# One written order of work for an attention-and-experts kernel, with row 0's attention placed ahead of its experts

## The chip, the cores and the metric

The kernel runs on one core of one Trainium2 chip. The metric is device microseconds of that core for one launch. Five engines work side by side, each through its own list of instructions in order: TensorE (PE in the rows; its weight loads are PEld), VectorE (DVE), ScalarE (ACT), GpSimd (POOL) and SyncE (SP, which here only issues DMAs). They meet at semaphores.

## The reference

All in fp32, for 16 rows (batch entries) of 1024 tokens with 256 channels:

```python
xn = _layernorm(x)                                   # no scale, no offset
# attention, one head of 256, causal
scores = einsum('bqe,bke->bqk', xn @ Wq, xn @ Wk) / sqrt(256)
attn = softmax(where(tril, scores, -inf)) @ (xn @ Wv)
# 16 experts of 64 hidden values, the best 4 of each token
p = sigmoid(xn @ expert_sel.T)
sel_val, sel_index = top_k(p, 4);  sel_val = sel_val / clip(sum(sel_val), 1e-9) * route_scale
values_all = einsum('bteh,ehv->btev', relu(einsum('btd,edh->bteh', xn, keys)), values)
out = x + attn + sum over the 4 chosen of values_all * sel_val
```

## The kernel before, in words

**Arithmetic.** Each fp32 operand of a matmul is split into a high part (rounded to fp32r by ScalarE) and a low part (operand minus high part, by VectorE), and a product is three matmuls: high by high, high by low, low by high (`three`, L751; L840 to L844 in `down`). So whatever TensorE writes goes to ScalarE (`..._hi`), then to VectorE (`..._lo`), and only then can TensorE use it as an operand.

**Pieces of work.** The whole order is made of these, and the text uses their letters, with the row and the number of the piece where needed:
- `T` (4 in a row): transposes of the normalised tokens of 256 tokens, from `xp` into a bank of the ring; from there to `xt_hi`, `xt_lo`.
- `V` (8): values and expert logits of 128 tokens, six matmuls of 272 columns, to `v_hi`, `e_logit`, `v_lo`. It needs the `T` of its tokens.
- `Q` (4): queries (times the product of Wq and Wk), six matmuls of 512 columns, to `q_hi`, `q_lo`.
- `S` (8): scores of 128 queries against all keys up to them, into `ps_s`; VectorE masks them (L628) and takes the maximum (L630), ScalarE takes the exponential into `prob` (L512, called `E` in the new order).
- `PT`: transposes of `prob`, up to four tiles of 128 in a bank of the ring, to `pt_hi`, `pt_lo`. Queries 4 to 7 have two of them.
- `A` (8): attention output of 128 queries, 3 matmuls for each tile of keys, into `ps_pv`; VectorE adds it to `xres` (L614, L621).
- `U` (16, "units"): first expert matmuls, 256 tokens by 256 hidden values, 12 matmuls into `ps_u`; VectorE applies relu and the gates (`gated`, L595, `hid`), ScalarE rounds (`h_hi`; `H` in the new order), VectorE subtracts (`h_lo`, L603; `L` in the new order).
- `D` (16): the second expert matmuls of a unit, 12 into `ps_acc`. Four units fill it; then VectorE adds it to `xres` (L610), before the next `D` may start.
- `C`: choice of the four experts on VectorE (L645 to L663); `G`: one transpose of the gates (L792), copied to `gate_t` (L567; `GL` in the new order), written to DRAM, and read back in eight DMAs that repeat each gate over 64 partitions (`gates`, in four blocks).
- `M`, `N`: layer norm of the row after next on VectorE (L540 to L549, and L556 per pair of token tiles).

**Staging.** While row r has its attention and experts, row r+1 has its `T`, `V`, `C`, `Q`, `G`, and row r+2 its loads, `M` and `N`. Each engine runs one body per row (`period`). Attention of a row lies between its first nine units; the rest of the units (the tail) lies between the `Q`s of the next row.

**What sets the order.** Tables of jobs (L42 to L44, L62, L68) name after which `S`, `U` or `D` a `T` or `V` comes, and each of the four engines walks them in its own loop. On TensorE, step i of the eight is `S` i, `U` i, `D` i-1, `A` i-1, `PT` i, with the jobs of the tables between. Two rules tie the pieces together: a job may take its bank of the ring when the job that had it before has its low part (L763, L764), and `PT`, `T`, `V` take two banks in turn. The last lines of a row and the first of the next are, on TensorE, `U` 15, `D` 14, `D` 15, and then:

```python
                up(q, 0)

                pe.wait_ge(ring_free, q.at(N1, N0 - AFTER_Q1))
                for i in range(NT):
                    scores(q, i)
```

**The start.** Row 0 has its `T`, `V`, `C`, `Q` and `G` alone, with the weights being split beside them (GpSimd makes the low parts, L430 and L445). Then `U` 0, `S` 0, `U` 1, `T` of row 1, and the rest of row 0. The weights are loaded into the space of `gates`, so the DMAs that fill `gates` also wait until they are split.

## Time and profile before

| | us |
|---|---|
| median of three runs | 1505.57 (1505.53 to 1505.66) |
| the profiled execution's own time | 1505.19 |
| its span in the trace | 1503.4 |
| TensorE busy | 1448.7 (96%) |
| VectorE busy | 992.3 (66%) |
| ScalarE busy | 478.7 (32%) |
| granted TensorE clock, mean | 0.994 of full |

The span is what the trace covers; the execution's own time is 1.79 us longer. A matmul row gives its start and a modelled length that overlaps the next one's start, so the pace of TensorE is read from the distance between starts. The trace shows fifteen spans of a row that are alike, 91.75 us each where all is staged, and a start of some 50 us that is not.

### The profile page before, as it was taken

How to read it: one execution, taken by the hardware profiler on the slowest of the kernel's cores; microseconds unless marked ns; L12 is line 12 of the kernel's file. 1: busy time of each engine (PE TensorE's matmuls, PEld its weight loads, DVE VectorE, ACT ScalarE, POOL GpSimd, SP SyncE). 2: the span in 40 equal slices, each digit the busy share in tenths (PEclk: the TensorE clock that was granted, in tenths of full speed). 3: DMA queues.
4: the chain of work that ended last, by engine and by line, in shares of the span. 5: the costliest groups of instructions: out<-in, count | busy, mean ns of one | idle time of the engine just before them, and what ended most of it. 6: DMA issues, size and time to landing. Idle time of an engine off the chain costs nothing.

```text
span 1503.4 us, 27427 instructions
## 1 busy us (share of the span) xinstructions
PE 1448.7 (96%) x11032; PEld 1404.1 (93%) x11032; DVE 992.3 (66%) x2482; ACT 478.7 (32%) x1096; POOL 44.7 (3%) x42
## 2 busy tenths in 40 slices
...
GB/s 167 140 22 107 85 52 141 15 125 67 74 125 9 142 49 97 104 22 161 17 108 91 29 157 23 113 80 59 134 15 122 70 83 116 14 136 23 104 60 22
DMA packets 124045, 123.28 MB, mean 82 GB/s; under 512 B 4880, under 2 KB 123664, under 8 KB 123920
## 3 DMA queue, kind: packets, MB, share of 16 engines
...
q14 instruction: 37, 0.30, 0.1%
...
## 4 chain that ended last, share of the span: by engine, by line
PE 82%; DVE 11%; ACT 3%; issue 2%; DMA 1%; SPq 0%; DVEq 0%
PE ps_acc L840 7%; PE ps_u L757 7%; PE ps_u L756 7%; PE ps_u L755 7%; PE ps_acc L842 6%; PE ps_acc L844 6%; PE ps_s L755 5%; PE ps_s L757 5%; PE ps_s L756 5%; PE ps_pv L757 5%; PE ps_pv L756 5%; PE ps_pv L755 5%; PE ps_ring L777 4%; PE ps_ring L755 3%; DVE hid L595 3%; PE ps_ring L757 3%
## 5 line engine op out<-in xcount | busy, mean ns | idle before, releaser
L840 PE MATMUL ps_acc<-dn_hi,h_hi 128*128 128x256 f32 x1024 | 296.1, 289 | 17.7 <-DVE h_lo L603 11.8
L755 PE MATMUL ps_u<-xt_hi,up_hi 128*128 128x256 f32 x1024 | 291.7, 285 | 0.0
L842 PE MATMUL ps_acc<-dn_lo,h_hi 128*128 128x256 f32 x1024 | 289.5, 283 | 0.0
L844 PE MATMUL ps_acc<-dn_hi,h_lo 128*128 128x256 f32 x1024 | 289.5, 283 | 0.0
L757 PE MATMUL ps_u<-xt_hi,up_lo 128*128 128x256 f32 x1024 | 289.4, 283 | 0.0
L756 PE MATMUL ps_u<-xt_lo,up_hi 128*128 128x256 f32 x1024 | 289.4, 283 | 0.0
L456 ACT ACTIVATE h_hi<-hid 128x512 fp32r<-128x512 f32 x256 | 161.1, 629 | 387.7 <-DVE hid L595 385.4
L603 DVE TENSOR_TENSOR h_lo<-hid,h_hi 128x512 fp32r<-128x512 f32 x256 | 176.8, 691 | 121.4 <-ACT h_hi L456 117.3
L840 PEld LDWEIGHTS ps_acc<-dn_hi,h_hi 128*128 128x128 f32 x1024 | 195.9, 191 | 23.7 <-DVE h_lo L603 15.1
L595 DVE SCALAR_TENSOR_TENSOR hid<-ps_u,gates 128x512 f32<-128x512 f32 x256 | 176.2, 688 | 59.7 <-PE ps_u L757 50.2
L755 PEld LDWEIGHTS ps_u<-xt_hi,up_hi 128*128 128x128 f32 x1024 | 195.5, 191 | 4.4
L756 PEld LDWEIGHTS ps_u<-xt_lo,up_hi 128*128 128x128 f32 x1024 | 195.7, 191 | 2.8
L842 PEld LDWEIGHTS ps_acc<-dn_lo,h_hi 128*128 128x128 f32 x1024 | 196.2, 192 | 0.0
L844 PEld LDWEIGHTS ps_acc<-dn_hi,h_lo 128*128 128x128 f32 x1024 | 196.0, 191 | 0.0
L757 PEld LDWEIGHTS ps_u<-xt_hi,up_lo 128*128 128x128 f32 x1024 | 195.6, 191 | 0.0
L757 PE MATMUL ps_pv<-v_hi,pt_lo 128*128 128x256 f32 x576 | 163.0, 283 | 0.0
L756 PE MATMUL ps_pv<-v_lo,pt_hi 128*128 128x256 f32 x576 | 163.0, 283 | 0.0
L755 PE MATMUL ps_pv<-v_hi,pt_hi 128*128 128x256 f32 x576 | 162.9, 283 | 0.0
L456 ACT ACTIVATE pt_hi<-ps_ring 128x512 fp32r<-128x512 f32 (+1 forms) x192 | 87.3, 490 | 202.2 <-PE ps_ring L777 202.0
L755 PE MATMUL ps_s<-xt_hi,q_hi 128*128 128x512 f32 (+4 forms) x384 | 141.0, 367 | 0.0
L512 ACT ACTIVATE prob<-ps_s,neg_max 128x128 f32<-128x128 f32 (+7 forms) x128 | 95.1, 743 | 124.0 <-DVE neg_max L630 121.8
L757 PE MATMUL ps_s<-xt_hi,q_lo 128*128 128x512 f32 (+4 forms) x384 | 131.6, 343 | 0.0
...
## 6 DMA issues: line engine op xcount, KB each, us to landing
gates<-gate_scratch SPq DMA_DIRECT2D x128, 512.0 KB, 12.6
...
```

The lines of the kernel that those rows point to most:

```text
L456: return nc.scalar.activation(to, of, ACT.Copy)
L512: nc.scalar.activation(prob[:, 0:n * banks].rearrange("p (a b) -> p a b", a=banks), ps_s[:, 0:banks, 0:n], ACT.Exp, bias=neg_max[:, i:i + ...
L595: nc.vector.scalar_tensor_tensor(out=hid[:, u % 2].rearrange("p a b -> p (a b)"), in0=ps_u[u % 2][:].rearrange("p a b -> p (a b)"), scalar ...
L603: nc.vector.tensor_tensor(h_lo[:, u % 2], hid[:, u % 2], h_hi[:, u % 2].bitcast(F32), ALU.subtract).then_inc(h_low, 1)
L755: nc.tensor.matmul(out_ap, s_hi, m_hi, start=(m == 0), stop=False)
L756: nc.tensor.matmul(out_ap, s_hi, m_lo, start=False, stop=False)
L757: ins = nc.tensor.matmul(out_ap, s_lo, m_hi, start=False, stop=(m == n - 1))
L777: ins = nc.tensor.transpose(bank[:, m * P:(m + 1) * P], prob[:, kt * P:(kt + 1) * P], ident[:])
L840: nc.tensor.matmul(ps_acc[:, t], hi, dn_hi[:, hc], start=first, stop=False, skip_group_check=True)
L842: nc.tensor.matmul(ps_acc[:, t], hi, dn_lo[:, hc], start=False, stop=False, skip_group_check=True)
L844: ins = nc.tensor.matmul(ps_acc[:, t], lo, dn_hi[:, hc], start=False, stop=final, skip_group_check=True)
```

## The change

One list, `WORK`, holds the pieces of all rows in one order, and every engine walks that list and does what is its own in each piece. What it holds is otherwise than before in these points:
- **From row to row.** `U` 0 of the next row (with its `H` and `L`) comes ahead of `D` 15. The units run one ahead of the steps: step i is `S` i, `U` i+1, `D` i, `A` i-1, `T` i, `PT` i. `V` 0, which followed `S` 1 directly, now follows `U` 2. `T` i comes behind `A` i-1 where it came behind `U`. `Q` 2 is placed between `D` 11 and `U` 13. `M` is cut in four pieces of two tiles, and two of the four `N` are done in the next row's steps 0 and 1.
- **Row 0.** After `Q` 2 and `G`, `S` 0 to `S` 4 with their `PT` and `A` come first, with `Q` 3, the layer norm of row 1, `T` 0, `T` 1 and `V` 0 between; the first `U` comes after `S` 5. From then on two units go with each of the steps 5 to 7. In the start the whole choice `C` comes ahead of the low parts of `Q` on VectorE.
- **Banks.** `G` uses `ps_pv` in place of a bank of the ring, with semaphores of its own. `Q` 0 and `Q` 1 of rows 1 to 15 use the two banks of the ring in turn, where they had the banks of `ps_s`.
- **Start.** GpSimd splits the second half of the expert weights only when the gates are chosen. The expert weights lie in the gate blocks 2 and 3, so that blocks 0 and 1 can be filled before they are split.

Counts and shapes of the instructions on TensorE, VectorE and ScalarE are what they were. The core of the diff:

```diff
@@ -39,129 +39,142 @@
 BIG = 3.0e38
 
 
-JOBS_AFTER_SCORES = {1: [("V", 0)], 2: [("V", 1)], 3: [("V", 2)], 4: [("V", 4)], 5: [("V", 6)]}
-JOBS_AFTER_UP = {0: [("T", 0)], 1: [("T", 1)], 2: [("T", 2)], 3: [("T", 3)], 4: [("V", 5)], 5: [("V", 7)]}
-JOBS_AFTER_DOWN = {3: [("V", 3)]}
-
-
...
+def units(r, u):
+
+    return [("U", r, u), ("H", r, u), ("L", r, u)]
+
+
+def turned(i, r):
+
+    return [("PT", r, i, j) for j in range(i // 4 + 1)]
+
+
+def before_first_gates():
+
+    p = 1
+    work = [("S", 0, 0), ("E", 0, 0), ("M", p, 0, 2), ("Q", 0, 3)] + turned(0, 0)
+    work += [("S", 0, 1), ("E", 0, 1), ("M", p, 2, 4), ("A", 0, 0)] + turned(1, 0)
+    work += [("S", 0, 2), ("E", 0, 2), ("M", p, 4, 8), ("A", 0, 1)] + turned(2, 0)
+    work += [("S", 0, 3), ("E", 0, 3), ("N", p, 0), ("A", 0, 2), ("T", p, 0)] + turned(3, 0)
+    work += [("S", 0, 4), ("E", 0, 4), ("N", p, 1), ("V", p, 0), ("A", 0, 3), ("T", p, 1)] + turned(4, 0)
+    return work
+
+
+def first_row():
+
+    p = 1
+    work = before_first_gates()
+    work += [("S", 0, 5), ("E", 0, 5), ("N", p, 2), ("V", p, 1), ("U", 0, 0), ("V", p, 2), ("H", 0, 0), ("L", 0, 0),
+             ("A", 0, 4)] + units(0, 1) + [("T", p, 2)] + turned(5, 0) + [("D", 0, 0)]
+    work += [("S", 0, 6), ("E", 0, 6), ("N", p, 3), ("V", p, 3), ("U", 0, 2), ("V", p, 4), ("H", 0, 2), ("L", 0, 2),
+             ("D", 0, 1), ("A", 0, 5)] + units(0, 3) + [("T", p, 3)] + turned(6, 0) + [("D", 0, 2)]
+    work += [("S", 0, 7), ("E", 0, 7), ("V", p, 5), ("U", 0, 4), ("V", p, 6), ("H", 0, 4), ("L", 0, 4),
+             ("D", 0, 3), ("A", 0, 6), ("U", 0, 5), ("V", p, 7), ("H", 0, 5), ("L", 0, 5)]
+    work += turned(7, 0) + [("D", 0, 4), ("C", p, 0)]
+    work += units(0, 6) + [("D", 0, 5), ("A", 0, 7), ("C", p, 1)]
+    work += units(0, 7) + [("D", 0, 6), ("Q", p, 0), ("C", p, 2)]
+    work += units(0, 8) + [("D", 0, 7), ("Q", p, 1), ("C", p, 3)]
+    work += units(0, 9) + [("G", p), ("GL", p), ("D", 0, 8)]
+    work += units(0, 10) + [("D", 0, 9), ("M", 2, 0, 2), ("Q", p, 2)]
+    work += units(0, 11) + [("D", 0, 10), ("M", 2, 2, 4)]
+    work += units(0, 12) + [("D", 0, 11), ("M", 2, 4, 6), ("Q", p, 3)]
+    work += units(0, 13) + [("D", 0, 12), ("M", 2, 6, 8)]
+    work += units(0, 14) + [("D", 0, 13), ("N", 2, 0)]
+    work += units(0, 15) + [("D", 0, 14), ("N", 2, 1)]
+    return work + units(p, 0) + [("D", 0, 15)]
+
+
+JOBS_BEFORE_UNIT = {3: [3], 4: [5], 5: [7]}
+JOBS_AFTER_UNIT = {1: [0], 2: [1], 3: [4], 4: [6]}
+JOBS_AFTER_DOWN = {2: [2]}
+NORM_STEP = {0: 2, 1: 3}
+CHOOSE_STEP = {5: [0], 6: [1, 2], 7: [3]}
+QUERY_AFTER_DOWN = {9: 0, 10: 1, 11: 2, 13: 3}
+STATS_AFTER_DOWN = {10: (0, 2), 11: (2, 4), 12: (4, 6), 13: (6, 8)}
+NORM_AFTER_DOWN = {13: 0, 14: 1}
+
+
+def later_row(r):
+
+    p, ahead = r + 1, r + 2
+    prep, work = p < NB, []
+
+    def jobs(table, i):
+        return [("V", p, t) for t in table.get(i, [])] if prep else []
+
     for i in range(NT):
+        work += [("S", r, i)] + jobs(JOBS_BEFORE_UNIT, i) + [("E", r, i)]
+        work += [("U", r, i + 1)] + jobs(JOBS_AFTER_UNIT, i) + [("H", r, i + 1), ("L", r, i + 1)]
+        work += [("D", r, i)] + jobs(JOBS_AFTER_DOWN, i)
+        if i:
+            work.append(("A", r, i - 1))
+        if prep and i in NORM_STEP:
+            work.append(("N", p, NORM_STEP[i]))
+        if prep and i < NBLK:
+            work.append(("T", p, i))
+        work += turned(i, r)
         if prep:
-            jobs += JOBS_AFTER_SCORES.get(i, []) + JOBS_AFTER_UP.get(i, []) + JOBS_AFTER_DOWN.get(i, [])
...
-CHOOSE_STEP = {6: 0, 7: 1}
-CHOOSE_UNIT = {8: 2, 9: 3}
-STATS_UNIT = {10: [0, 1, 2, 3], 11: [4, 5, 6, 7]}
-NORM_UNIT = {12: [0, 1], 13: [2, 3], 14: [4, 5], 15: [6, 7]}
-
-TAIL = [("U", 9), ("Q", 0), ("U", 10), ("Q", 1), ("G",), ("U", 11), ("Q", 2), ("U", 12), ("U", 13), ("Q", 3),
-        ("U", 14), ("U", 15)]
+            work += [("C", p, part) for part in CHOOSE_STEP.get(i, [])]
+    for u in range(NT + 1, NU):
+        work += units(r, u) + [("D", r, u - 1)]
+        if u == NT + 1:
+            work.append(("A", r, NT - 1))
+        if ahead < NB and u - 1 in STATS_AFTER_DOWN:
+            work.append(("M", ahead) + STATS_AFTER_DOWN[u - 1])
+        if ahead < NB and u - 1 in NORM_AFTER_DOWN:
+            work.append(("N", ahead, NORM_AFTER_DOWN[u - 1]))
+        if prep and u - 1 in QUERY_AFTER_DOWN:
+            work.append(("Q", p, QUERY_AFTER_DOWN[u - 1]))
+        if prep and u == 10:
+            work += [("G", p), ("GL", p)]
+    return work + (units(p, 0) if prep else []) + [("D", r, NU - 1)]
+
+
+START = [("X", 0), ("T", 0, 0), ("N", 0, 2), ("T", 0, 1), ("N", 0, 3), ("V", 0, 0), ("T", 0, 2), ("X", 1), ("V", 0, 1),
+         ("T", 0, 3), ("B", 0), ("V", 0, 2), ("XS",), ("V", 0, 3), ("V", 0, 4), ("B", 1), ("V", 0, 5), ("V", 0, 6),
+         ("V", 0, 7), ("C", 0, 0), ("C", 0, 1), ("C", 0, 2), ("C", 0, 3), ("GL", 0), ("B", 2), ("Q", 0, 0),
+         ("B", 3), ("Q", 0, 1), ("Q", 0, 2), ("G", 0)]
+WORK = START + first_row() + [piece for r in range(1, NB) for piece in later_row(r)]
...
+RING = [piece for piece in WORK if piece[0] in ("T", "V", "Q", "PT")]
+RING_NUMBER = {job: n for n, job in enumerate(RING)}
+
+
+def ring_bank(job):
+
+    n = RING_NUMBER[job]
+    return (2, 3, 0, 1)[n % 4] if job[1] == 0 and job[0] in "TVQ" else n % 2
+
+
+def ring_before():
+
+    before, at = {}, {}
+    for n, job in enumerate(RING):
+        before[job] = at.get(ring_bank(job))
+        at[ring_bank(job)] = n
+    return before
+
+
+RING_BEFORE = ring_before()
+
+
+def job_done(*job):
+
+    return RING_NUMBER[job] + 1
+
+
+UPDATES = [("attn",) + piece[1:] if piece[0] == "A" else ("moe", piece[1], piece[2] // UPB) for piece in WORK
+           if piece[0] == "A" or piece[0] == "D" and piece[2] % UPB == UPB - 1]
+
...
+        up_raw, dn_raw = (raw[:, n * HC * BLK:(n + 1) * HC * BLK] for n in (2, 3))
...
-            write_gates(start)
+            write_gates(0)
+            sp.wait_ge(w_lo, 2)
+            sp.wait_ge(a_full, DC)
+            sp.wait_ge(scratch_in, 16)
+            spread_gates(0)
+            spread_gates(1)
+            sp.wait_ge(experts_lo, 2)
+            spread_gates(2)
             sp.wait_ge(experts_lo, PIECES)
-            sp.wait_ge(scratch_in, 16)
-            for k in range(NBLK):
-                spread_gates(start, k)
...
+            spread_gates(3)
...
+            experts_low(0)
+            experts_low(1)
+            pool.wait_ge(gates_ready, 1)
+            experts_low(2)
+            experts_low(3)
+            for r in range(1, NB):
+                inverse_deviation(r, 0)
+                inverse_deviation(r, 1)
...
+            def ring(job):
+                kind, r, bank = job[0], job[1], ps_ring[ring_bank(job)]
+                if RING_BEFORE[job] is not None:
+                    pe.wait_ge(ring_free, RING_BEFORE[job] + 1)
...
-                else:
-                    pe.wait_ge(gates_ready, q.at(1, 2))
-                    ins = nc.tensor.transpose(bank[:, 0:P], gate_tok[:].rearrange("p e t -> p (e t)"),
-                                              ident[:])
+                                           xt_hi[:, r % 2, c, tok], xt_lo[:, r % 2, c, tok]) for c in range(DC)])
                 ins.then_inc(ring_full, 1)
 
-            def scores(q, i):
-                pe.wait_ge(exp_done, q.at(NT, 1 + i))
+            def turn_gates(r):
+                pe.wait_ge(gates_ready, r + 1)
+                if r:
+                    pe.wait_ge(x_updates, updated("attn", r - 1, NT - 1))
+                nc.tensor.transpose(ps_pv[:, 0:P], gate_tok[:].rearrange("p e t -> p (e t)"),
+                                    ident[:]).then_inc(gate_full, 1)
...
-                up(q, 0)
-
-                pe.wait_ge(ring_free, q.at(N1, N0 - AFTER_Q1))
-                for i in range(NT):
-                    scores(q, i)
-                    ring_all(JOBS_AFTER_SCORES, i)
-                    if i == 0:
-                        up(q, 1)
-                    elif i > 1:
-                        up(q, i)
-                    ring_all(JOBS_AFTER_UP, i)
-                    if i:
-                        down(q, i - 1)
-                    ring_all(JOBS_AFTER_DOWN, i)
-                    if i:
-                        attend(q, i - 1)
...
+            for step in WORK:
+                kind = step[0]
+                if kind == "X":
+                    query_key_matrix(step[1])
+                    if step[1] == 0:
+                        pe.wait_ge(ident_in, 16)
+                elif kind in ("T", "V", "Q", "PT"):
+                    ring(step)
+                elif kind == "S":
+                    scores(*step[1:])
+                elif kind == "U":
+                    up(*step[1:])
+                elif kind == "D":
+                    down(*step[1:])
+                elif kind == "A":
+                    attend(*step[1:])
+                elif kind == "G":
+                    turn_gates(step[1])
```

How that moves instructions, at three places. First TensorE where the start ends. Before (L755 to L757 are the three products, L792 is `G`, then `Q` 3 and the beginning of `U` 0):

```order
71 L757 MATMUL ps_ring<-xt_hi,a_lo 128x512
72 L792 MATMUL ps_ring<-ident,gate_tok 128x128
73 L755 MATMUL ps_ring<-xt_hi,a_hi 128x512
74 L756 MATMUL ps_ring<-xt_lo,a_hi 128x512
75 L757 MATMUL ps_ring<-xt_hi,a_lo 128x512
76 L755 MATMUL ps_ring<-xt_hi,a_hi 128x512
77 L756 MATMUL ps_ring<-xt_lo,a_hi 128x512
78 L757 MATMUL ps_ring<-xt_hi,a_lo 128x512
79 L755 MATMUL ps_u<-xt_hi,up_hi 128x256
```

After (L702 to L704 are the three products, L746 is `G`, L723 is a `PT`; the rows that follow the last are `S` 1):

```order
71 L704 MATMUL ps_ring0<-xt_hi,a_lo 128x512
72 L746 MATMUL ps_pv<-ident,gate_tok 128x128
73 L702 MATMUL ps_s<-xt_hi,q_hi 128x256
74 L703 MATMUL ps_s<-xt_lo,q_hi 128x256
75 L704 MATMUL ps_s<-xt_hi,q_lo 128x256
76 L702 MATMUL ps_s<-xt_hi,q_hi 128x256
77 L703 MATMUL ps_s<-xt_lo,q_hi 128x256
78 L704 MATMUL ps_s<-xt_hi,q_lo 128x256
79 L702 MATMUL ps_ring1<-xt_hi,a_hi 128x512
```

Scores of row 0 stand where the first expert matmuls stood.

Second, VectorE in step 5 of row 0 after the change (L625 is the maximum of `S` 5, L551 is `N` 2, L575 a low part, L589 the gated hidden values, L597 their low part):

```order
86 L625 TENSOR_REDUCE neg_max<-ps_s 128x1
87 L551 TENSOR_SCALAR xp<-xp,meanvar,rstd 128x256 [waits rstd_ready]
88 L551 TENSOR_SCALAR xp<-xp,meanvar,rstd 128x256
89 L575 TENSOR_TENSOR v_lo<-ps_ring,v_hi 128x256 [waits ring_hi]
90 L589 SCALAR_TENSOR_TENSOR hid<-ps_u,gates 128x512 [waits gates_in0,up_full]
91 L575 TENSOR_TENSOR v_lo<-ps_ring,v_hi 128x256 [waits ring_hi]
92 L597 TENSOR_TENSOR h_lo<-hid,h_hi 128x512 [waits h_high]
93 L608 RECIPROCAL row_inv<-row_sum 128x1 [waits exp_done]
94 L616 SCALAR_TENSOR_TENSOR xres<-ps_pv,row_inv,xres 128x256 [waits x_updates,xres_in2,pv_full,inv_ready]
95 L589 SCALAR_TENSOR_TENSOR hid<-ps_u,gates 128x512 [waits up_full]
96 L597 TENSOR_TENSOR h_lo<-hid,h_hi 128x512 [waits h_high]
97 L575 TENSOR_TENSOR xt_lo<-ps_ring,xt_hi 128x2x256 [waits ring_hi]
```

The low part of `T` 2 (the last row) stands behind both halves of `U` 1.

Third, VectorE where row 0 ends and row 1 begins. Before (L595 gated hidden values, L603 their low part, L556 `N`, L610 the experts' sum, L628 and L630 `S` 0):

```order
158 L595 SCALAR_TENSOR_TENSOR hid<-ps_u1,gates 128x512
159 L603 TENSOR_TENSOR h_lo<-hid,h_hi 128x512
160 L556 TENSOR_SCALAR xp<-xp,meanvar,rstd 128x256 x2
161 L610 TENSOR_TENSOR xres<-ps_acc,xres 128x512
162 L595 SCALAR_TENSOR_TENSOR hid<-ps_u0,gates 128x512
163 L628 TENSOR_TENSOR ps_s<-ps_s,mask 128x128
164 L630 TENSOR_REDUCE neg_max<-ps_s 128x1
165 L587 TENSOR_TENSOR xt_lo<-ps_ring0,xt_hi 128x2x256
166 L603 TENSOR_TENSOR h_lo<-hid,h_hi 128x512
```

After:

```order
165 L589 SCALAR_TENSOR_TENSOR hid<-ps_u1,gates 128x512
166 L597 TENSOR_TENSOR h_lo<-hid,h_hi 128x512
167 L551 TENSOR_SCALAR xp<-xp,meanvar,rstd 128x256 x2
168 L589 SCALAR_TENSOR_TENSOR hid<-ps_u0,gates 128x512
169 L597 TENSOR_TENSOR h_lo<-hid,h_hi 128x512
170 L604 TENSOR_TENSOR xres<-ps_acc,xres 128x512
171 L623 TENSOR_TENSOR ps_s<-ps_s,mask 128x128
172 L625 TENSOR_REDUCE neg_max<-ps_s 128x1
173 L589 SCALAR_TENSOR_TENSOR hid<-ps_u1,gates 128x512
```

Both halves of the next row's `U` 0 now stand ahead of the sum that takes `D` 15.

## Rows read from the trace of the kernel before

**Rows 1.** The page: span, and busy time of the engines.

```profile
span 1503.4 us, 27427 instructions
PE 1448.7 (96%) x11032; PEld 1404.1 (93%) x11032; DVE 992.3 (66%) x2482; ACT 478.7 (32%) x1096; POOL 44.7 (3%) x42
```

**Rows 2.** Waits of PE: total us, how often, the longest.

```profile
PE ps_acc L840 <- DVE h_lo L603: 11.8, 16, 0.7
PE ps_ring L755 <- DVE xt_lo L587: 9.6, 14, 0.7
...
PE ps_ring L792 <- DVE gate_tok L663: 6.7, 1, 6.7
PE ps_acc L840 <- DVE xres L610: 5.9, 14, 0.4
PE ps_ring L777 <- ACT prob L512: 5.8, 1, 5.8
```

**Rows 3.** Busy time in stretches; the last columns: granted clock, DMA share, GB/s.

```profile
50.00:60.00 10.00, 9.91 (x65) 9.95 (x66) 7.25 (x16) 4.27 (x14) 0.00 (x0) 0.78 1.09 200
...
181.75:273.50 91.75, 89.91 (x692) 87.31 (x691) 61.72 (x156) 29.51 (x68) 2.02 (x2) 1.00 0.32 82
```

**Rows 4.** Timeline of PE to 56 us: start, length, what, [idle before it].

```profile
33.83 0.45 PE L792 MATMUL ps_ring<-ident,gate_tok 128*128 128x128 f32 x1 [6.72 <-DVE gate_tok L663]
...
38.66 0.28 PE L756 MATMUL ps_s<-xt_lo,q_hi 128*128 128x256 f32 x1
38.78 0.28 PE L757 MATMUL ps_s<-xt_hi,q_lo 128*128 128x256 f32 x1
...
43.65 0.68 PE L770 MATMUL ps_ring<-ident,xp 128*128 128x128 f32 x4 [2.79 <-DVE xp L556]
50.09 0.45 PE L777 MATMUL ps_ring<-ident,prob 128*128 128x128 f32 x1 [5.75 <-ACT prob L512]
...
50.55 0.41 PE L756 MATMUL ps_s<-xt_lo,q_hi 128*128 128x256 f32 x1
50.76 0.41 PE L757 MATMUL ps_s<-xt_hi,q_lo 128*128 128x256 f32 x1
...
55.99 0.42 PE L755 MATMUL ps_s<-xt_hi,q_hi 128*128 128x384 f32 x1
```

**Rows 5.** Timeline of DVE: the choice, the gates and the first gated unit.

```profile
29.94 2.03 DVE L658 TENSOR_TENSOR chosen<-sel_prob,others 128x128 f32<-128x128 f32 x1
...
33.23 0.45 DVE L663 SCALAR_TENSOR_TENSOR gate_tok<-chosen,route_sb,gate_inv 128x128 f32<-128x128 f32 x1 [0.16 <-DVE gate_inv L662]
...
48.23 0.69 DVE L595 SCALAR_TENSOR_TENSOR hid<-ps_u,gates 128x512 f32<-128x512 f32 x1 [2.79 <-DMA gates<-gate_scratch]
```

**Rows 6.** Timeline of all engines at the end of row 3.

```profile
410.34 0.69 DVE L595 SCALAR_TENSOR_TENSOR hid<-ps_u,gates 128x512 f32<-128x512 f32 x1 [0.15 <-PE ps_u L757]
...
411.74 0.69 DVE L603 TENSOR_TENSOR h_lo<-hid,h_hi 128x512 fp32r<-128x512 f32 x1 [0.70 <-ACT h_hi L456]
...
412.48 0.39 PE L840 MATMUL ps_acc<-dn_hi,h_hi 128*128 128x256 f32 x1 [0.74 <-DVE h_lo L603]
```

**Rows 7.** Timeline of step 4 of row 3: a `V`'s matmul and low part, mask, maximum, exponential.

```profile
342.86 0.29 PE L755 MATMUL ps_ring<-wv_hi,xt_hi 128*128 128x272 f32 x1
...
344.30 0.42 DVE L587 TENSOR_TENSOR v_lo<-ps_ring,v_hi 128x256 fp32r<-128x256 f32 x1 [0.75 <-ACT e_logit L474]
...
347.08 0.30 DVE L628 TENSOR_TENSOR ps_s<-ps_s,mask 128x128 f32<-128x128 f32 x1 [0.43 <-PE ps_s L757]
347.41 0.82 DVE L630 TENSOR_REDUCE neg_max<-ps_s 128x1 f32<-128x640 f32 x1
...
348.27 0.80 ACT L512 ACTIVATE prob<-ps_s,neg_max 128x640 f32<-128x640 f32 x1
```

**Rows 8.** SP's issues of the gates, at the start and in row 3's tail.

```profile
36.25 18.40 SPq L359 DMA_DIRECT2D gates<-gate_scratch  x8
...
397.42 11.66 SPq L359 DMA_DIRECT2D gates<-gate_scratch  x6
```

572 lines of the change are left out of this document (210 added, 362 removed).

## The prediction

> **What bounds the kernel now.** I read the page first: TensorE is busy 1448.7 of 1503.4 us, VectorE 992.3, ScalarE 478.7 [rows 1]. The change leaves TensorE's instructions as many and as long as they are, so it can win only TensorE's idle time, 54.7 us, and what a low clock costs. Then TensorE's waits [rows 2]. After the start there are three kinds, each once in a row: `D` 15 waits for its own `h_lo` (11.8 us, 16 times, 0.74 each), `V` 0 for the low part of its `T` (9.6 us, 14 times, 0.69 each), `D` 12 for the sum of the experts (5.9 us, 14 times, 0.42 each). Together they are 27.3 us, and a staged row shows nothing else: 91.75 us of which TensorE is busy 89.91 [rows 3], and 0.74 + 0.69 + 0.42 = 1.85. Then the timeline of the start [rows 4]: TensorE stands for 6.72 us before `G`, 2.79 before `T` 0 of row 1, 5.75 before the first `PT`. The last one is the wait for the gates in DRAM: VectorE could gate the first unit only at 48.23 [rows 5], and the maximum of `S` 0 is behind it in its list.
>
> The low clock shows in the same rows: matmuls of 256 columns start 0.12 us apart at 38.66 (the level of 2.4 GHz) and 0.21 apart at 50.55 (1.2 GHz) [rows 4]. The mean grant from 50 to 60 us is 0.78 [rows 3]. Before 50.09 TensorE had stood for 5.75 us; the pause of 2.79 had not brought the clock down, since the four transposes after it take 0.68 us.
>
> **From row to row (rows 1 to 15, and the tail of row 0).** Three waits are given cover.
>
> `D` 15. The chain from a unit's last matmul to its `D` is 0.2 us to `hid`, then from 410.34 to 412.48, so about 2.3 us [rows 6]. Only `D` 14 (12 matmuls of 0.12, 1.43 us) covered it. Now `U` 0 of the next row lies there too, 2.86 us in all: 0.55 to spare. The last row has no next one and keeps its wait. Saved: 15 x 0.74 = 11.1.
>
> `V` 0. Between `T` 0 and `V` 0 now lie `PT` 0, `S` 1 (0.72) and `U` 2 (1.43), 2.3 us, where `PT` 0 and `S` 1 lay. I followed VectorE's list from `U` 12 on with row durations, each instruction starting some 0.08 us before the last one's printed end: `N` 2 goes ahead of the low part of `T` 0 (0.7 us), the low part is done about 0.5 us before `V` 0 wants its bank. Saved: 9.6.
>
> `D` 12. `Q` 2 (six matmuls of 0.23, 1.4 us) now stands between `D` 11 and `U` 13, so the cover is 2.8 us and the sum is ready about 1.6 us after `D` 11. Saved: 5.9.
>
> New: `PT` 2 takes the bank of `V` 2. Low part of a `V`: 344.30 + 0.42 against the first matmul at 342.86, so 1.86 us [rows 7]; what lies between is the `V` itself 0.75, `A` 1 with six matmuls 0.71, `T` 2 0.35, so 1.81. With the semaphore that is a wait of 0.1, 14 times: 1.4. Everywhere else I find at least 0.3 us of cover. These 0.1 to 0.5 us are not shown by any row; if all covers fail, the 1.85 us of a row stay (0 saved), if `PT` 2 is free too, 26.6. I take 26.6 - 1.4 = 25.2, since the covers are whole groups of matmuls; both ends go to the rivals and the range.
>
> **Row 0, up to `S` 5.** The choice on VectorE goes ahead of two low parts of `Q`, 2 x 0.61, and GpSimd no longer runs when `chosen` is computed, which took 2.03 us there [rows 5] and would take about 0.3, so `gate_tok` is ready at 33.7 - 1.2 - 1.7 = 30.8. Before, from that point to the first gated unit were 48.23 - 33.68 = 14.55 us; so the gates will be there at about 45.4. Nothing waits for them, if the first `U` comes at 56.
>
> TensorE does `G` at 30.9. VectorE copies it and takes the low parts of `Q` 0 and `Q` 1, 0.3 + 2 x 0.61, so `S` 0 starts at 32.85. It starts at the low clock, as before after 6.72 us idle: from 33.83 the 128x256 pace of 0.12 was back by 37.2. So `S` 0 takes 1.3, `Q` 3 2.6, to 36.7. From there each step is a chain: `S` i, 0.2, mask and maximum (347.08 to 348.23 for 640 keys, about 0.75 for 256), exponential (0.6 to 1.0, 0.2 more for its sum) [rows 7], `PT` i, with `A` i-1 inside the chain's idle time. VectorE's own list adds to it: the low parts of `Q` 3 and `PT` 0 before the maximum of `S` 1, four tiles of `M` (about 1.95) before the sum of `A` 1, `N` 0 and `N` 1 (0.65 each) before `T` 0 and `T` 1. I get these starts: `S` 1 36.8, `S` 2 39.95, `S` 3 43.1, `S` 4 47.65, `S` 5 53.85 (its second `PT` waits 0.9 us for the low part of `T` 1), end of `S` 5 55.95. TensorE idles about 6 us of this, in pieces under 2.8.
>
> Work done by then, at full pace: `Q` 3 1.4, `S` 0 to 5 7.7, 15 transposes of `prob` 1.35, `T` 0 and 1 0.7, `V` 0 0.75, `A` 0 to 3 (30 matmuls) 3.6: 15.5. Before, by the same 55.95, TensorE was about to start `S` 2 at 55.99 [rows 4]: `Q` 3 1.4, `U` 0 and 1 2.85, `S` 0 and 1 1.45, `T` 0 and 1 0.7, `PT` 0 and 1 0.25, `V` 0 0.75, `D` 0 1.4, `A` 0 0.35: 9.2. So the new order is 6.3 us ahead. Bounds: it cannot be more than the 5.75 + 2.79 us of idle before `T` 0 and `PT` 0, plus 2.9 for the earlier gates, plus some 4 us of low clock, 15; at the least it is 6.3 less 6, if each of the five chains is 1.2 us longer. I take 6.3.
>
> **Row 0, behind `S` 5.** Here I find waits that were not there. In steps 5 and 6 the second `PT` needs the bank of the `T` placed just before it, and that `T`'s low part stands behind `hid` and `h_lo` of the unit before (the order of VectorE shown above): `hid` 0.2 to 0.9 after the `U`, `h_hi` 1.5, `h_lo` 2.2, `xt_lo` 2.9, while TensorE needs only 0.7 for `T` and the first `PT`: 2.2 us, twice. In step 7 `V` 7 stands directly ahead of the `PT`s: 1.86 less 0.75 and 0.35, 0.9 with the semaphore. And `G` of row 1 comes behind `U` 9, when VectorE has taken the gated halves of `U` 8, the sum, a low part of `Q` and the 2 us of the last part of `C`: gates at 6.7 us after `U` 8, `G` reached at 4.3, a wait of 2.4. Together 7.7 us on the path, since TensorE's list stops there. Bounds: 0, if VectorE were quicker in all four, and 12, if every chain has another 1 us. I take 7.7.
>
> **The sum.** 1503.4 - 25.2 - 6.3 + 7.7 = 1479.6 us of span. With the 1.8 us around the span the execution would take 1481.4; the profiled execution of before (1505.19) lies 0.4 under its median (1505.57), so the median comes to 1482: 23.8 us or 1.6% faster.
>
> **Rivals.**
>
> A, the clock stays low in row 0's attention. In my walk TensorE has six or more pauses of up to 1.9 us from 37.5 to 56 and works about two thirds of the time. For it: after `S` 0 there are only some 4 us of dense work before the first pause, and before the change the level came back only after 3.4 and 4.1 dense us [rows 4]. Against it: the pause of 2.79 did not lower it. Price: `S` 1 to 5 and the `PT`s lie in the chain, 7.0 + 1.3 us of work that takes twice as long, 8.3; `A` and `V` partly hide. 1482 + 8 = 1490. The Trainium skill has a rule that speaks for it (TensorE: Matmul & The Clock Gate, "A second HAM failure mode: psum-queue depth-cycling"): a TensorE that idles for moments between groups of matmuls can swing between its two levels, and pays at each swing. By that rule the time would be about 1490, with no such swing 1482; the trace of before has no stretch of many short pauses to decide it.
>
> B, the waits of a row come back at another place. VectorE has one unit's chain (two instructions and 0.7 us of idle for ScalarE) and `M`, `N` or `Q` work in a tail where two groups of matmuls give it 2.86 us; its list needs about 3.0 in three of the seven units. If the 0.5 us of cover are used up at `D` 13 to `D` 15 and at `V` 0, about half of the 1.85 us returns, 15 x 0.7 = 10: 1492. For it: VectorE needs 61.7 us of work in 91.75 and stands idle for ScalarE's rounding at every unit. Against it: the units with `Q` beside them give back 1.4 us each.
>
> C, row 0 runs without the four new waits, or its attention stage is quicker: 1482 - 8 = 1474.
>
> D, slower than before: the gates come too late for `U` 0 of the next row. From the first of their DMAs at 36.25 to `hid` at 48.23 were 12 us, so in row 3 the first block is there at about 409.4 (first DMA 397.42 [rows 8]), and wanted at 415.6. `G` to that gating shortens by 1.4 us now, so 4.8 us are left; SP needs 11.66 us for its six issues there. If the block came 6.5 us later than that, each row would lose the 1.7 it wins; from there on the kernel is slower, at 8 us late by 15 x 1.5 = 23 us: 1505 + 23 = 1528. Against it: nothing is added to that queue.
>
> E, the change does nothing: the total is fixed by something that the list doesn't move. Nothing in the rows says so; TensorE waits for VectorE and not for a DMA after 50 us. 1505.
>
> **How the numbers follow.** Forecast as worked out 0.56, A 0.14, B 0.15, C 0.10, D 0.03, E 0.02. The likeliest is 1482. Its own error, from the bounds of row 0, is some 5 us either way; the range takes in A and most of B and C: 1473 to 1493. A measurement of this kernel tells 0.2% (3 us) from no change. Faster by more than that: forecast, A, B, C, 0.95; the same 0.02; slower 0.03.
>
> **What would show it.** In the profile after: no wait of `ps_acc` for `h_lo` but one of 0.7; none of `ps_acc` for the experts' sum; if `V` 0 waits, less than 0.3 each; a small wait for `v_lo` once in a row; a staged row of 90.0 us. In row 0: first `S` at about 33, sixth done at about 56, granted clock near 1 from 38 on (A: near 0.5), a wait for `xt_lo` of about 2 us twice before a `PT`, and one for `gate_tok` of about 2.4. A staged row above 91 would make the prediction wrong in its main term; a wait for DMA `gates` at a row's first unit would mean D.

## The result, and the profile after

The changed kernel takes 1471.87 us (median of four runs, 1470.82 to 1472.09) against 1505.55 us for the kernel before: a ratio of 0.978 (95% interval 0.9767 to 0.9792), 33.7 us less. The forecast was 1482 us with a range of 1473 to 1493, so the direction was right and the gain was 10 us larger than worked out; the time lies 1 us under the range.

The page of the kernel after, span and busy time, for [rows 1]:

```profile
span 1470.1 us, 27437 instructions
PE 1441.6 (98%) x11032; PEld 1401.1 (95%) x11032; DVE 993.8 (68%) x2482; ACT 477.7 (32%) x1096; POOL 45.7 (3%) x42
```

The waits of TensorE in the kernel after (total, how often, the longest), for [rows 2]; the row on the DMA at the very start, those on `xp` and one of 0.2 for a `v_lo` are left out:

```profile
...
PE ps_pv L746 <- DVE gate_tok L656: 6.0, 2, 3.7
PE ps_ring L723 <- DVE xt_lo L575: 4.3, 3, 1.9
PE ps_ring L723 <- ACT prob L487: 1.6, 2, 0.9
PE ps_s L702 <- DVE q_lo L575: 1.6, 1, 1.6
...
PE ps_ring L723 <- DVE v_lo L575: 0.9, 2, 0.6
PE ps_pv L702 <- DVE pt_lo L575: 0.9, 2, 0.7
PE ps_acc L803 <- DVE h_lo L597: 0.7, 1, 0.7
...
```

The three kinds that came in every row are gone. What is left of `h_lo` is the very last `D`. Everything else lies ahead of 142 us, in the start and row 0.

Stretches of the kernel after: a staged row, and three pieces around 80 us (columns as in [rows 3]: span, then PE, PEld, DVE, ACT and POOL busy, granted clock, DMA share, GB/s):

```profile
227.50:316.74 89.24, 89.24 (x692) 87.09 (x691) 61.95 (x155) 29.40 (x69) 2.11 (x2) 1.00 0.34 84
...
80.50:81.20 0.70, 0.70 (x8) 0.70 (x7) 0.21 (x1) 0.45 (x1) 0.00 (x0) 1.00 0.94 294
81.20:84.50 3.30, 3.30 (x13) 2.91 (x13) 0.56 (x1) 0.04 (x1) 0.00 (x0) 0.50 0.47 168
84.50:86.30 1.80, 1.80 (x9) 1.42 (x9) 0.00 (x0) 0.00 (x0) 0.00 (x0) 0.96 0.00 0
```

A staged row takes 89.24 us where it took 91.75 [rows 3]: 2.51 less, and not the 1.85 that the wait table gave. TensorE is busy in all of it. With the same matmuls as before it is "busy" 89.24 where it was 89.91, so 0.67 us of what had counted as busy was not work.

TensorE's timeline after, at the places that the walk through row 0 had named (start, length, what, idle before it), for [rows 4]:

```profile
30.56 0.48 PE L746 MATMUL ps_pv<-ident,gate_tok 128*128 128x128 f32 x1 [3.71 <-DVE gate_tok L656]
32.62 0.58 PE L702 MATMUL ps_s<-xt_hi,q_hi 128*128 128x256 f32 x1 [1.58 <-DVE q_lo L575]
38.44 0.39 PE L702 MATMUL ps_pv<-v_hi,pt_hi 128*128 128x256 f32 x1 [0.70 <-DVE pt_lo L575]
39.79 0.41 PE L723 MATMUL ps_ring<-ident,prob 128*128 128x128 f32 x2 [0.73 <-ACT prob L487]
43.03 0.52 PE L723 MATMUL ps_ring<-ident,prob 128*128 128x128 f32 x3 [0.86 <-ACT prob L487]
...
53.78 0.33 PE L723 MATMUL ps_ring<-ident,prob 128*128 128x128 f32 x1 [0.53 <-DVE xt_lo L575]
...
65.15 0.44 PE L723 MATMUL ps_ring<-ident,prob 128*128 128x128 f32 x2 [1.90 <-DVE xt_lo L575]
...
80.17 0.55 PE L723 MATMUL ps_ring<-ident,prob 128*128 128x128 f32 x3 [1.90 <-DVE xt_lo L575]
81.14 0.34 PE L807 MATMUL ps_acc<-dn_hi,h_lo 128*128 128x256 f32 x1
81.28 0.41 PE L803 MATMUL ps_acc<-dn_hi,h_hi 128*128 128x256 f32 x1
81.49 0.42 PE L805 MATMUL ps_acc<-dn_lo,h_hi 128*128 128x256 f32 x1
...
96.54 0.65 PE L723 MATMUL ps_ring<-ident,prob 128*128 128x128 f32 x4 [0.57 <-DVE v_lo L575]
...
116.66 0.33 PE L746 MATMUL ps_pv<-ident,gate_tok 128*128 128x128 f32 x1 [2.33 <-DVE gate_tok L656]
```

`S` 0 starts at 32.6 (32.85 was worked out), `S` 5 right behind the `PT` at 53.78, at 53.86 (53.85). The two waits of a `PT` for a `T` show 1.90 each (2.2 was worked out), the one of a `PT` for `V` 7 shows 0.57 (0.9), the one of `G` 2.33 (2.4). From 81.28 on the matmuls start 0.21 us apart: the clock has fallen to 1.2 GHz, for 3.4 us.

### The profile page after: what moved, and what is told of

Read it like the earlier page. It is cut to its first block, busy times and chain, and to the rows that moved or that the text cites. A ratio compares the mean times of both kernels' runs of the same rounds, so it can differ in the third digit from the quotient of the medians.

```text
span 1470.1 us, 27437 instructions
## 1 busy us (share of the span) xinstructions
PE 1441.6 (98%) x11032; PEld 1401.1 (95%) x11032; DVE 993.8 (68%) x2482; ACT 477.7 (32%) x1096; POOL 45.7 (3%) x42
## 4 chain that ended last, share of the span: by engine, by line
PE 96%; DVE 2%; ACT 1%; issue 0%; DMA 0%; DVEq 0%
PE ps_acc L803 8%; PE ps_acc L807 8%; PE ps_acc L805 8%; PE ps_u L704 8%; PE ps_u L703 8%; PE ps_u L702 8%; PE ps_s L702 5%; PE ps_s L704 5%; PE ps_s L703 5%; PE ps_pv L702 5%; PE ps_pv L703 5%; PE ps_pv L704 5%; PE ps_ring L723 4%; PE ps_ring L702 4%; PE ps_ring L703 4%; PE ps_ring L704 4%
## 5 line engine op out<-in xcount | busy, mean ns | idle before, releaser
L702 PE MATMUL ps_u<-xt_hi,up_hi 128*128 128x256 f32 x1024 | 291.4, 285 | 0.0
L803 PE MATMUL ps_acc<-dn_hi,h_hi 128*128 128x256 f32 x1024 | 290.6, 284 | 0.7 <-DVE h_lo L597 0.7
L704 PE MATMUL ps_u<-xt_hi,up_lo 128*128 128x256 f32 x1024 | 289.5, 283 | 0.0
L597 DVE TENSOR_TENSOR h_lo<-hid,h_hi 128x512 fp32r<-128x512 f32 x256 | 177.2, 692 | 156.3 <-ACT h_hi L461 151.1
L589 DVE SCALAR_TENSOR_TENSOR hid<-ps_u,gates 128x512 f32<-128x512 f32 x256 | 175.9, 687 | 56.1 <-PE ps_u L704 53.4
L702 PEld LDWEIGHTS ps_u<-xt_hi,up_hi 128*128 128x128 f32 x1024 | 195.4, 191 | 4.2
L704 PEld LDWEIGHTS ps_u<-xt_hi,up_lo 128*128 128x128 f32 x1024 | 195.6, 191 | 0.0
L702 PE MATMUL ps_pv<-v_hi,pt_hi 128*128 128x256 f32 x576 | 163.3, 283 | 0.9 <-DVE pt_lo L575 0.9
L704 PE MATMUL ps_pv<-v_hi,pt_lo 128*128 128x256 f32 x576 | 163.1, 283 | 0.0
L702 PE MATMUL ps_s<-xt_hi,q_hi 128*128 128x512 f32 (+4 forms) x384 | 141.4, 368 | 1.6 <-DVE q_lo L575 1.6
L704 PE MATMUL ps_s<-xt_hi,q_lo 128*128 128x512 f32 (+4 forms) x384 | 131.7, 343 | 0.0
L703 PE MATMUL ps_s<-xt_lo,q_hi 128*128 128x512 f32 (+4 forms) x384 | 131.6, 343 | 0.0
```

Of the source, the lines that this page charges most:

```text
L589: nc.vector.scalar_tensor_tensor(out=hid[:, u % 2].rearrange("p a b -> p (a b)"), in0=ps_u[u % 2][:].rearrange("p a b -> p (a b)"), scalar ...
L597: nc.vector.tensor_tensor(h_lo[:, u % 2], hid[:, u % 2], h_hi[:, u % 2].bitcast(F32), ALU.subtract).then_inc(h_low, 1)
L702: nc.tensor.matmul(out_ap, s_hi, m_hi, start=(m == 0), stop=False)
L703: nc.tensor.matmul(out_ap, s_hi, m_lo, start=False, stop=False)
L704: ins = nc.tensor.matmul(out_ap, s_lo, m_hi, start=False, stop=(m == n - 1))
L803: nc.tensor.matmul(ps_acc[:, t], hi, dn_hi[:, hc], start=first, stop=False, skip_group_check=True)
```

## What a wait really costs

One matmul of 256 columns starts 0.12 us after the other, but its modelled length is 0.28 us, so its row reaches 0.16 us over the next start. When TensorE then stands still, the first 0.16 us of it lie inside the last row's length and are not shown as idle. TensorE's timeline of the kernel before, around `D` 12 of row 3:

```profile
402.12 0.28 PE L756 MATMUL ps_u<-xt_lo,up_hi 128*128 128x256 f32 x1
402.24 0.28 PE L757 MATMUL ps_u<-xt_hi,up_lo 128*128 128x256 f32 x1
402.94 0.36 PE L840 MATMUL ps_acc<-dn_hi,h_hi 128*128 128x256 f32 x1 [0.42 <-DVE xres L610]
403.13 0.28 PE L842 MATMUL ps_acc<-dn_lo,h_hi 128*128 128x256 f32 x1
403.25 0.28 PE L844 MATMUL ps_acc<-dn_hi,h_lo 128*128 128x256 f32 x1
```

From 402.24 to 402.94 are 0.70 us where 0.12 are needed: 0.58 lost for 0.42 shown. The first matmul after the pause then takes 0.19 to the next start in place of 0.12. So the wait costs 0.65. In the same way `D` 15 costs 1.00 for 0.74 shown (its first matmul starts 1.02 after the one before it, the next 0.22 later), and `V` 0 0.93 for 0.69; together 2.58 in a row for 1.85. I call this theory W (shown idle plus about 0.25 us for each wait), and the forecast's reading theory I (shown idle alone). Five kernels were run on it.

**`u0_alone`**, the first part alone on the kernel before, on TensorE only:

```diff
-                up(q, 0)
+                if q.turn == 0 and q.half == 0:
+                    up(q, 0)
...
+                if not q.last:
+                    up(q, 0, ahead=1)
                 down(q, NU - 1)
```

> One part alone, on the kernel before: TensorE does unit 0 of the next row ahead of the last down, the other engines keep their lists. Theory W (a wait of TensorE costs its shown idle plus about 0.26 us: 0.16 in which the modelled end of the last matmul hides the idle, and a slower first matmul): each row 1.00 us shorter, 15 times, 15.0 us less than before, 1490.5. Theory I (a wait costs what the wait table shows): 15 x 0.74 = 11.1 less, 1494.4. If the other two waits of a row grow by what this one gives back: no change.

Measured 1489.53 us, ratio to before 0.990 (0.9885 to 0.9915), 15.4 us under the runs of before beside it: W's number (15.0), and more than the 11.1 us that I allows. A staged row went from 91.75 to 90.73.

**`q2_alone`**, the third part alone on the kernel before:

```diff
-("U", 11), ("Q", 2), ("U", 12), ("U", 13), ("Q", 3)
+("U", 11), ("U", 12), ("Q", 2), ("U", 13), ("Q", 3)
```

> One part alone, on the kernel before: Q 2 between units 12 and 13, so that the sum of the experts is covered ahead of down 12. Its wait showed 0.42 us, 14 times. Theory W: 0.64 to 0.68 each, 9.2 us less than before, 1496.0. Theory I (the shown idle alone): 5.9 less, 1499.3. If Q 2's cover was needed where it stood (down 11 then waits for h_lo): less than 3.

Measured 1496.33 us, 0.9945 (0.9931 to 0.996), 8.7 us less; spans 1494.6 against 1503.4. Nearer W (9.2) than I (5.9).

**`last_down_back`**, the first part undone in the changed kernel:

```diff
-    return work + (units(p, 0) if prep else []) + [("D", r, NU - 1)]
+    return work + [("D", r, NU - 1)] + (units(p, 0) if prep else [])
```

> The changed kernel with the last down of rows 1 to 14 put back ahead of the next row's unit 0. Theory W: the wait of ps_acc for h_lo is back 14 times with 0.74 us shown, and each costs 1.00: 14.0 more than the changed kernel, 1485.9, or more if the first down of the next row, now 2.15 us behind its unit, waits too. Theory I: 14 x 0.74 = 10.4 more, 1482.2.

Measured 1493.89 us, 22 us more than the changed kernel, and above both numbers (14.0 and 10.4 more). Its wait table:

```profile
PE ps_acc L803 <- DVE h_lo L597: 15.9, 15, 1.3
```

The wait is 1.08 us in a staged row and not 0.74, since `N` and the low part of `Q` 3 now stand ahead of `U` 15's gating on VectorE. And TensorE's timeline where the first `D` of the next row follows `U` 1 has a wait with no mark at all:

```profile
413.58 0.28 PE L703 MATMUL ps_u<-xt_lo,up_hi 128*128 128x256 f32 x1
413.70 0.28 PE L704 MATMUL ps_u<-xt_hi,up_lo 128*128 128x256 f32 x1
414.00 0.39 PE L803 MATMUL ps_acc<-dn_hi,h_hi 128*128 128x256 f32 x1
414.22 0.28 PE L805 MATMUL ps_acc<-dn_lo,h_hi 128*128 128x256 f32 x1
```

0.30 from 413.70 to 414.00 and 0.22 to the next, where 0.12 each are needed: 0.28 us lost. Of that 0.18 is standing still, of which the last matmul's row covers 0.16, and no idle is marked. With both, W gives 1.08 + 0.26 + 0.28 = 1.62 for a row, or 22.7 in 14 rows.

**`v0_early`**, the second part undone:

```diff
-JOBS_BEFORE_UNIT = {3: [3], 4: [5], 5: [7]}
-JOBS_AFTER_UNIT = {1: [0], 2: [1], 3: [4], 4: [6]}
+JOBS_BEFORE_UNIT = {1: [0], 3: [3], 4: [5], 5: [7]}
+JOBS_AFTER_UNIT = {2: [1], 3: [4], 4: [6]}
```

> The changed kernel with the first V of a row put back directly behind the second scores, in rows 1 to 14. By my walk the low part of the first transposes then comes about 0.7 us late. Theory W: the shown idle plus 0.25 each, 14 x 0.95 = 13.3 more than the changed kernel, 1485.2. Theory I: 14 x 0.7 = 9.8, 1481.7. If another piece gives the time back, less than either.

Measured 1486.69 us, 14.8 more than the changed kernel. The expectation (13.3 and 9.8) assumed 0.7 shown for each wait. The trace shows 0.82 for each of the 14, so W says 15.0 and I says 11.5.

**`both_back`**, both of these at once.

> Both of these edits at once. Theory W: their costs add, about 27 us more than the changed kernel, 1499, since each wait stands alone in its row with matmuls packed tight between. A theory of shared slack (one wait's pause lets VectorE catch up, so that the second is shorter) expects under 20 more.

Measured 1509.43 us, 37.6 more. That is 10 above the expected 27, which had taken 14 for `last_down_back`; the two as measured alone sum to 36.8. The costs add, and there is no shared slack. With these two orders undone all of the change's gain is gone (ratio to before 1.0032, 1.002 to 1.0044).

In one table, with the length of a staged row (from `S` 0 to the next row's `S` 0) and what its trace shows as TensorE's idle:

| kernel | shown waits of a row, us | row, us | over 89.25 | not shown |
|---|---|---|---|---|
| after | none | 89.25 | | |
| `v0_early` | 0.82 | 90.31 | 1.06 | 0.24 |
| `u0_alone` | 0.59 + 0.41 | 90.73 | 1.48 | 0.48 in two |
| `last_down_back` | 1.08 (and one unmarked) | 90.87 | 1.62 | 0.54 in two |
| `q2_alone` | 0.69 + 0.74 | 91.17 | 1.92 | 0.49 in two |
| before | 0.69 + 0.74 + 0.42 | 91.75 | 2.50 | 0.65 in three |
| `both_back` | 1.08 + 0.90 (and one unmarked) | 92.00 | 2.75 | 0.77 in three |

The part that is not shown is 0.22 to 0.27 us for each marked wait (0.28 for the unmarked one), whether the wait is 0.41 or 1.08 long.

## Row 0: what placing the attention first was worth

In the kernel after, row 1's `S` 0 starts at 141.24; before it started at 140.23. So the whole of the start and row 0 became 1.0 us longer, though two waits at its end (1.65 us by W) went. Theory R: the 6 us won up to `S` 5 were lost again to the new waits and to the stretch of low clock. Theory P: the order is worth its 6 us, and without it the kernel would be that much slower.

Traces of one order do not begin alike: `G` of row 0, with the same pieces ahead of it, starts at 30.56 in the changed kernel's trace and at 28.65 in that of `last_down_back`. So where `G` has not moved, the time of row 1's `S` 0 is also counted from it.

**`row0_as_later`** gives row 0 the order of the other rows, with `Q` 3, the layer norm of row 1 and `U` 0 ahead of it. The changed start up to `G` stays:

```diff
-WORK = START + first_row() + [piece for r in range(1, NB) for piece in later_row(r)]
+WORK = START + [("Q", 0, 3), ("M", 1, 0, 8), ("N", 1, 0), ("N", 1, 1)] + units(0, 0) + [piece for r in range(NB) for piece in later_row(r)]
```

> The changed kernel with row 0 in the order of the later rows (unit 0, scores 0, unit 1, then the first down, which waits for the gates); rows 1 to 15 and the start stay. In the trace of the changed kernel row 1's scores start at 141.2, in that of before at 140.2 with 1.6 us of waits at its row's end. Theory R (placing attention first won some 6 us at the start and lost them again to four new waits and a fall of the clock): the first down starts at about 47.3, the rest of the row is packed, row 1's scores start at about 138, so 2 to 5 us less than the changed kernel: 1467 to 1470. Theory P (attention first is worth its 6 us): 6 us more, 1478.

Measured 1467.15 us, 0.9749 (0.9733 to 0.9765): 4.7 us less than the changed kernel. Behind `G` its trace has one pause in row 0, 8.9 us, until the gates are there, and from then on none; row 1's `S` 0 starts at 136.84:

```profile
PE ps_acc L803 <- DVE h_lo L597: 9.7, 2, 8.9
...
46.96 0.58 PE L803 MATMUL ps_acc<-dn_hi,h_hi 128*128 128x256 f32 x1 [8.94 <-DVE h_lo L597]
47.34 0.41 PE L805 MATMUL ps_acc<-dn_lo,h_hi 128*128 128x256 f32 x1
```

R holds: with the same start, attention first as written costs 4.0 us (row 1's `S` 0 counted from `G`: 110.68 against 106.71) to 4.7 us (medians).

**`t_ahead`** takes away the two waits of a `PT` for the `T` before it:

```diff
-             ("A", 0, 4)] + units(0, 1) + [("T", p, 2)] + turned(5, 0) + [("D", 0, 0)]
+             ("A", 0, 4), ("T", p, 2)] + units(0, 1) + turned(5, 0) + [("D", 0, 0)]
-             ("D", 0, 1), ("A", 0, 5)] + units(0, 3) + [("T", p, 3)] + turned(6, 0) + [("D", 0, 2)]
+             ("D", 0, 1), ("A", 0, 5), ("T", p, 3)] + units(0, 3) + turned(6, 0) + [("D", 0, 2)]
```

> The changed kernel with T 2 and T 3 of row 0 placed ahead of the units 1 and 3, so that the second PT of steps 5 and 6 finds its bank free. Theory W: 2 x (1.90 + 0.26) = 4.3 us less than the changed kernel, 1467.6, and the clock stretch at 81 to 84.5 us (1.2 GHz, 1.8 us lost) stays. Theory C (those pauses brought the clock down): that stretch goes too, 6.1 us less, 1465.8.

Measured 1467.24 us, 4.6 less, nearer W's 4.3 than C's 6.1. Counted from row 0's `G`, row 1's `S` 0 comes 4.35 us earlier. The stretch at 81 us is gone, as C said, but there is another one, from 112.9 to 116.3, behind the pause before `G` of row 1. Stretches of this kernel:

```profile
110.00:120.00 10.00, 8.60 (x54) 8.35 (x55) 5.04 (x14) 1.86 (x3) 0.00 (x0) 0.83 0.28 78
80.00:90.00 10.00, 10.00 (x81) 9.80 (x80) 5.17 (x10) 2.54 (x7) 0.00 (x0) 1.00 0.08 26
```

So both were half right: W's price of the waits holds, with one stretch of low clock behind the start in either trace. The stretch at 81 us belongs to the two pauses: the traces of `v0_early`, `last_down_back` and `both_back`, which have them, show it too, 0.8 to 1.5 us behind the second one, and this trace does not. The same pause of 2.33 before `G` is in the changed kernel, with no fall behind it; why it has one here is not shown.

**`row0_waits_moved`** adds two edits to that: `V` 7 ahead of `U` 5, and `G` behind `U` 10:

```diff
-             ("D", 0, 3), ("A", 0, 6), ("U", 0, 5), ("V", p, 7), ("H", 0, 5), ("L", 0, 5)]
+             ("D", 0, 3), ("A", 0, 6), ("V", p, 7), ("U", 0, 5), ("H", 0, 5), ("L", 0, 5)]
-    work += units(0, 9) + [("G", p), ("GL", p), ("D", 0, 8)]
-    work += units(0, 10) + [("D", 0, 9), ("M", 2, 0, 2), ("Q", p, 2)]
+    work += units(0, 9) + [("D", 0, 8)]
+    work += units(0, 10) + [("G", p), ("GL", p), ("D", 0, 9), ("M", 2, 0, 2), ("Q", p, 2)]
```

> The same two edits, V 7 ahead of unit 5, and the transpose of the gates behind unit 10 in place of unit 9. Theory W: four waits go, 1.90 + 1.90 + 0.57 + 2.33 shown and 0.26 each, 7.7 us, and 1.8 of clock: 9.5 less than the changed kernel, 1462.4. If the time is given back later in row 0, less than 5 us.

Measured 1463.96 us, 7.9 less where 9.5 were expected. Its clock is 1.00 from 40 us on, and the four waits are gone. But a `D` now waits 1.1 us for its `h_lo` (1.4 with what isn't shown; 9.5 less 1.4 is 8.1), because the choice stands ahead of `U` 9's halves on VectorE: part of the wait of `G` had only moved.

**`attention_at_once`** changes the start too: low parts of `Q` 0 and `Q` 1 ahead of the rest of the choice, `G` behind `S` 2, the layer norm of row 1 later. `G` then shares `ps_pv` with `A` 0 and `A` 1 and waits for the one, as the other waits for `G`:

```diff
-         ("V", 0, 7), ("C", 0, 0), ("C", 0, 1), ("C", 0, 2), ("C", 0, 3), ("GL", 0), ("B", 2), ("Q", 0, 0),
-         ("B", 3), ("Q", 0, 1), ("Q", 0, 2), ("G", 0)]
+         ("V", 0, 7), ("C", 0, 0), ("B", 2), ("Q", 0, 0), ("B", 3), ("Q", 0, 1), ("C", 0, 1), ("Q", 0, 2)]
...
+    work = [("S", 0, 0), ("E", 0, 0), ("C", 0, 2), ("Q", 0, 3)] + turned(0, 0)
+    work += [("S", 0, 1), ("E", 0, 1), ("C", 0, 3), ("A", 0, 0)] + turned(1, 0)
+    work += [("S", 0, 2), ("G", 0), ("GL", 0), ("E", 0, 2), ("M", p, 0, 4), ("A", 0, 1)] + turned(2, 0)
...
```

> As the kernel with the row-0 waits moved, and in the start the low parts of Q 0 and Q 1 come ahead of the rest of the choice on VectorE, scores 0 to 2 of row 0 ahead of the transpose of the gates, and the layer norm of row 1 later. TensorE should then begin scores 0 at about 27.4 in place of 32.6, without the 3.7 + 1.6 us of idle and the 3 us at 1.2 GHz behind them. The gates come about 5 us later, at 50, where the first unit wants them. Theory: 4 to 6 us less than the kernel with the row-0 waits moved, 1457 to 1458. Rival: VectorE's list is the bound of this stage (8.5 of 10 us busy from 40 to 50), since it takes the choice as well, and less than 2 us are won.

Measured 1460.02 us, 0.9704 (0.969 to 0.9718), 3.9 less than the one before it. `S` 0 starts at 27.84, and the mean granted clock is 1.0. `S` 0 comes 5.2 us earlier than in the kernel before it, and row 1's `S` 0 3.3 us earlier (130.70 against 134.01), so 1.9 us are paid back. VectorE is 9.05 of 10 us busy from 30 to 40 us, and TensorE waits longer there, 2.8 us in all for `pt_lo` where it was 0.7, and 1.0 for `gate_t`. So the gain is just under the theory's 4 to 6, with part of the rival's cause in it.

**`attention_and_choice`** moves the last part of the choice for row 1 behind `U` 9's low part, and `G` behind `Q` 2:

```diff
-    work += units(0, 8) + [("D", 0, 7), ("Q", p, 1), ("C", p, 3)]
-    work += units(0, 9) + [("D", 0, 8)]
-    work += units(0, 10) + [("G", p), ("GL", p), ("D", 0, 9), ("M", 2, 0, 2), ("Q", p, 2)]
+    work += units(0, 8) + [("D", 0, 7), ("Q", p, 1)]
+    work += units(0, 9) + [("C", p, 3), ("D", 0, 8)]
+    work += units(0, 10) + [("D", 0, 9), ("Q", p, 2), ("G", p), ("GL", p), ("M", 2, 0, 2)]
```

> As the kernel with attention at once, and in row 0 the last part of the choice for row 1 goes behind unit 9's low part on VectorE, with the transpose of the gates behind Q 2. It takes away the one wait that its trace has between 100 and 110 us (ps_acc for h_lo, 1.1 us shown). Theory W: 1.1 + 0.26 = 1.4 us less, 1458.6. Rival: the 2 us of the choice then delay unit 10 and the wait only moves, 1460.

Measured 1459.71 us: not told from 1460.02. The wait went (0.15 us is left there), and row 1's `S` 0 starts 2.0 us earlier in its trace, 128.69 against 130.70. But row 0's `S` 0, with the same pieces ahead of it, starts 2.5 us earlier too (25.38 against 27.84), so nothing was won behind it in this execution. What differs is the granted clock, which fell at 31.3 us and came back at 38.1, where `attention_at_once` had 1.00 throughout. What stood ahead of the fall were three short waits:

```profile
28.22 0.30 PE L722 MATMUL ps_ring<-ident,prob 128*128 128x128 f32 x1 [0.47 <-ACT prob L486]
...
29.85 0.38 PE L701 MATMUL ps_pv<-v_hi,pt_hi 128*128 128x256 f32 x1 [0.63 <-DVE pt_lo L574]
...
31.21 0.58 PE L722 MATMUL ps_ring<-ident,prob 128*128 128x128 f32 x2 [0.74 <-ACT prob L486]
```

```profile
30.50:31.00 0.50, 0.00 (x0) 0.00 (x0) 0.35 (x2) 0.50 (x2) 0.00 (x0) 1.00 0.00 0
31.00:31.50 0.50, 0.29 (x3) 0.32 (x3) 0.27 (x2) 0.06 (x1) 0.00 (x0) 0.81 0.00 0
31.50:32.00 0.50, 0.50 (x4) 0.50 (x3) 0.28 (x2) 0.18 (x1) 0.00 (x0) 0.50 0.00 0
```

So the clock can differ between two kernels, in a stretch that both do in the same order, by more than this edit is worth. These two are the fastest kernels here, 12 us (0.8%) under the changed one.

## Why the prediction was wrong

- **What bounds the kernel** was right: TensorE's idle time was the only thing to win, and TensorE is now busy for all of a staged row.
- **From row to row: the failed step.** The three waits went, each by the cover that was named, and nothing took their place. The small new wait at `PT` 2 is there, below what a row marks as idle: in row 3, `T` 2 and `PT` 2 take 0.76 us to the start of `S` 3, where transposes as many take 0.69 at places with no wait. But the term was mis-sized. It took 0.74, 0.69 and 0.42 from the wait table, and wrote that 91.75 less 89.91 confirmed them. That was no second witness, since both come from the same modelled matmul ends. Start to start in the timeline, the waits were 1.00, 0.93 and 0.65. Measured on the rows: 2.51 for each staged row in place of 1.75; over rows 1 to 14, with the shorter gain of row 14, 34.3 us where the forecast had 24.0. That is 10.3 us, the whole miss, and row 0 gave 0.8 of it back.
- **Row 0 up to `S` 5** was right within 0.3 us at the start of each of the six `S`.
- **Row 0 behind `S` 5**: the four waits came where they were named and with their sizes. Their shown idle is 6.7 us, and 7.7 with what is not shown, so the 7.7 of the forecast is right, in part by luck: the chains were worked out somewhat too long, and the unshown part was left out. Not foreseen was that the clock would fall once (81.2 to 84.6 us, 1.7 us lost). Row 1's `S` 0 was to start 0.2 us later than before and started 1.0 later.
- **Rival A** did not come in the changed kernel. Over the attention stage, with pauses up to 0.86 us, the grant stayed 1.00 from 40 to 60 us; it fell later, behind a pause of 1.90 us. By the rule of the Trainium skill (TensorE: Matmul & The Clock Gate, "A second HAM failure mode: psum-queue depth-cycling") short idling between groups of matmuls can swing the clock. The attention stage of the changed kernel does not bear it out. That of `attention_and_choice`, whose start is in another order, does: there the clock fell behind waits of 0.47, 0.63 and 0.74 us. So rival A was a real one, and that the changed kernel was spared it may be luck.
- **The argument against rival A** was a misreading. It said that the pause of 2.79 us had not lowered the clock in the kernel before. It had: the grant is 1.00 up to 44.0 us and 0.50 from 44.1 on, within the four transposes that end this pause and ahead of the pause of 5.75 us (the second row covers them):

```profile
43.00:43.65 0.65, 0.00 (x1) 0.03 (x1) 0.65 (x3) 0.00 (x0) 0.65 (x1) 1.00 0.94 222
43.65:44.35 0.70, 0.68 (x4) 0.39 (x4) 0.70 (x3) 0.00 (x0) 0.21 (x1) 0.81 1.15 247
44.35:45.00 0.65, 0.00 (x0) 0.00 (x0) 0.65 (x3) 0.00 (x0) 0.00 (x0) 0.50 0.61 102
```

- **Rivals B and D** did not come: no wait came back in a row, no DMA `gates` is waited for at a row's first unit. **Rival C**'s time, 1474, lies nearest to the measured one, but by another cause: the four waits that it left out of row 0 came.
- **The range** was too narrow at the fast end: it took 26.6 us, the sum of the shown waits, as the most that could be won there, and rows 1 to 14 alone gave 34.3.
